# Spreading the log decays of two chunks at once, and weighing from PSUM, in a selective-scan kernel

### What is the reference?

```python
x = x + _L0_conv_ref(_gn(x), ...)
x = x + _L1_conv_ref(_gn(x), ...)
...
xs = _cross_scan(xi)                       # 4 directions of 4096 tokens
...
dt = jax.nn.softplus(dts + dtb)
decay = jnp.exp(dt * As)                   # one per token and head
xu = dt[..., None] * us
...
def step(h, inp):
    dec, xu_t, b_t, c_t = inp
    h = dec[:, :, None, None] * h + xu_t[..., None] * b_t[:, :, None, :]
    y = jnp.einsum('bkdn,bkn->bkd', h, c_t)
    return (h, y)
```

### Which lines change?

`spread_a` runs for even chunks only and writes the four halves of two chunks (128 x 1536 f16) in one instruction, in step t for chunks t+2 and t+3 where it was t+1; `r16` holds two such pairs, in the arena, and `a16` has the two halves of a chunk side by side. For VectorE's chunks (even) ScalarE writes the exponential back into its bank in place, and VectorE weighs from the bank; the bank is free again when the weighing is done. For GpSimd's chunks (odd) the exponential goes into `ee`, which has two slots where it had four.

```diff
--- before.py
+++ after.py
@@ -143,8 +143,7 @@
         dt = sb("dt", NC * R)
         aa = sb("aa", NC * R)
 
-        a16 = sb("a16", 2 * NC * R, F16)[:, :].rearrange("p (k n) -> p k n", k=2)
-        r16 = sb("r16", 2 * 2 * Q * R, F16)[:, :].rearrange("p (s k n) -> p s k n", s=2, k=2)
+        a16 = sb("a16", 2 * NC * R, F16)[:, :].rearrange("p (c k r) -> p c k r", k=2, r=R)
         rstds = sb("rstds", 4 * NBLK)[:, :].rearrange("p (i n) -> p i n", i=4)
         wsuf = sb("wsuf", NC * R)
         ecum = sb("ecum", NC * R)
@@ -152,7 +151,7 @@
         dec = sb("dec", 2 * SLOT)
 
         xT = sb("xT", L)
-        ARENA = 40660
+        ARENA = 40872
 
         arena = sb("arena", ARENA)
 
@@ -205,9 +204,10 @@
         ud = take(4 * HALF * 2 * Q, ring_at0).rearrange("p (s g k t) -> p s g k t", s=4, g=HALF, k=2)
         up = take(4 * R * DH).rearrange("p (s n) -> p s n", s=4)
         ring_at = at[0]
-        ee = take(WRING * R * Q).rearrange("p (s n) -> p s n", s=WRING)
+        ee = take(WRING // 2 * R * Q).rearrange("p (s n) -> p s n", s=WRING // 2)
         mk = take(WRING * R * Q).rearrange("p (s n) -> p s n", s=WRING)
 
+        r16 = take(2 * 4 * Q * R // 2).bitcast(F16).rearrange("p (s k n) -> p s k n", s=2, k=4)
         decf = take(NST)
 
         ch = take(4 * 4 * HALF * Q, ring_at0).rearrange("p (s k g d t) -> p s k g d t", s=4, k=2, g=HALF, d=2)
@@ -380,8 +380,8 @@
         def on_pool(o, c):
             return c % SHARE[o] == SHARE[o] - 1
 
-        def weigh_g(eng, c):
-            return eng.tensor_tensor(mk[:, c % WRING].rearrange("p (r t) -> p r t", r=R), ee[:, c % WRING].rearrange("p (r t) -> p r t", r=R),
+        def weigh_g(eng, c, decays):
+            return eng.tensor_tensor(mk[:, c % WRING].rearrange("p (r t) -> p r t", r=R), decays,
                                      gm3[:, c, :].unsqueeze(1).broadcast_to((128, R, Q)), ALU.mult)
 
         def weighed(eng, img, o, c):
@@ -820,10 +820,14 @@
 
                     def log_decay(c):
 
-                        pe.wait_ge(r_ready, n0 + (c + 1))
-                        reuse(pe, e_ready, n0, c, 2)
-
-                        for k, part in enumerate((r16[:, c % 2, 0, :], r16[:, c % 2, 1, :])):
+                        pe.wait_ge(r_ready, n0 // 2 + (c // 2 + 1))
+                        if c >= 2:
+                            if on_pool(o, c - 2):
+                                pe.wait_ge(e_ready, n0 + (c - 1))
+                            else:
+                                weighed(pe, img, o, c - 2)
+
+                        for k, part in enumerate((r16[:, c // 2 % 2, c % 2 * 2, :], r16[:, c // 2 % 2, c % 2 * 2 + 1, :])):
                             i = mm(bank[2 + c % 2][:, 0:R * Q], after16[:, :], part, start=(k == 0), stop=(k == 1))
                         i.then_inc(d_ready, 1)
 
@@ -1131,9 +1135,13 @@
 
                     def decay(c):
                         act.wait_ge(d_ready, n0 + (c + 1))
-                        if c >= WRING:
-                            weighed(act, img, o, c - WRING)
-                        ac(ee[:, c % WRING, :].rearrange("p (r t) -> p r t", r=R), bank[2 + c % 2][:, 0:R * Q].rearrange("p (t r) -> p r t", r=R), ACT.Exp).then_inc(e_ready, 1)
+                        d = bank[2 + c % 2][:, 0:R * Q]
+                        if on_pool(o, c):
+                            if c >= WRING:
+                                weighed(act, img, o, c - WRING)
+                            ac(ee[:, c // 2 % (WRING // 2), :].rearrange("p (r t) -> p r t", r=R), d.rearrange("p (t r) -> p r t", r=R), ACT.Exp).then_inc(e_ready, 1)
+                        else:
+                            ac(d, d, ACT.Exp).then_inc(e_ready, 1)
 
                     def keep_inner(c):
 
@@ -1241,7 +1249,7 @@
 
                         pool.wait_ge(e_ready, n0 + (c + 1))
                         reuse(pool, inner_ready, n0, c, WRING)
-                        weigh_g(nc.gpsimd, c).then_inc(m_pool, 1)
+                        weigh_g(nc.gpsimd, c, ee[:, c // 2 % (WRING // 2)].rearrange("p (r t) -> p r t", r=R)).then_inc(m_pool, 1)
 
 
                     def weigh_b(c):
@@ -1469,8 +1477,8 @@
 
 
                         own(v.tensor_scalar(aclip[:, :], aa[:, :], -1000.0, None, ALU.max))
-                        own(v.tensor_copy(a16[:, 0, :], aclip[:, :]))
-                        own(v.tensor_tensor(a16[:, 1, :], aclip[:, :], a16[:, 0, :], ALU.subtract))
+                        own(v.tensor_copy(a16[:, :, 0, :], rc(aclip)))
+                        own(v.tensor_tensor(a16[:, :, 1, :], rc(aclip), a16[:, :, 0, :], ALU.subtract))
 
                     SOFTPLUS = {EARLY: log_dt, EARLY + 1: one_plus, EARLY + 2: dt_and_a, EARLY + 3: a_in_halves}
 
@@ -1497,10 +1505,13 @@
                     ph.end()
 
                     def spread_a(c):
-                        reuse(dve, d_ready, n0, c, 2)
-                        v.tensor_tensor(r16[:, c % 2].rearrange("p k (t r) -> p k t r", r=R),
-                                        a16[:, :, R * c:R * c + R].unsqueeze(2).broadcast_to((128, 2, Q, R)),
-                                        tri16[:, :].rearrange("p (t r) -> p t r", r=R).unsqueeze(1).broadcast_to((128, 2, Q, R)),
+
+                        if c % 2:
+                            return
+                        reuse(dve, d_ready, n0, c + 1, 4)
+                        v.tensor_tensor(r16[:, c // 2 % 2].rearrange("p k (t r) -> p k t r", r=R),
+                                        a16[:, c:c + 2].rearrange("p c k r -> p (c k) r").unsqueeze(2).broadcast_to((128, 4, Q, R)),
+                                        tri16[:, :].rearrange("p (t r) -> p t r", r=R).unsqueeze(1).broadcast_to((128, 4, Q, R)),
                                         ALU.mult).then_inc(r_ready, 1)
 
                     def scale_u(c):
@@ -1518,7 +1529,7 @@
 
                         dve.wait_ge(e_ready, n0 + (c + 1))
                         reuse(dve, inner_ready, n0, c, WRING)
-                        weigh_g(v, c).then_inc(m_dve, 1)
+                        weigh_g(v, c, bank[2 + c % 2][:, 0:R * Q].rearrange("p (t r) -> p r t", r=R)).then_inc(m_dve, 1)
 
                     def add_inner(c):
                         q, k = divmod(c, YB)
@@ -1528,7 +1539,7 @@
 
                     v.memset(state(0)[:, :, 0:1], 0.0)
                     v.memset(state(1)[:, :, NC:SLOT], 0.0)
-                    skewed([(1, spread_a), (0, scale_u), (-1, weigh_g_main), (-5, add_inner)])
+                    skewed([(2, spread_a), (0, scale_u), (-1, weigh_g_main), (-5, add_inner)])
                     ph.end()
```

### What did one profiled run look like?

The page is one execution under the profiler, slowest core; times in us unless marked ns, Lnnn a source line. Parts: engine busy times, 40 slices in busy tenths (PEclk is TensorE's granted clock), DMA queues, the critical chain, the costliest instruction groups (busy, mean ns, idle before and its releaser), DMA issues.

```text
span 1420.2 us, 45873 instructions; the slowest of 8 cores (1408.8 to 1420.2 us)
## 1 busy us (share of the span) xinstructions
PE 1286.2 (91%) x19976; PEld 926.3 (65%) x19976; DVE 858.5 (60%) x1338; ACT 662.3 (47%) x1506; POOL 433.9 (31%) x665
## 2 busy tenths in 40 slices
PE   4999999988989988879989999999898999888897
PEld 4977873455557954547988778534555588545587
DVE  2522247959872269994553122598699523999664
ACT  2344314446664446664333443145466544566451
POOL 7000000006664116565220000000276640456650
PEclk9999999999999999999979999999999999999998
DMA  5000000001000010010010000000100000100001
GB/s 85 2 1 1 1 1 0 1 2 26 4 4 2 3 24 3 4 38 12 13 34 2 1 1 1 0 0 1 25 4 4 3 3 2 25 4 4 3 3 46
DMA packets 25734, 13.86 MB, mean 10 GB/s; under 512 B 24704, under 2 KB 25280, under 8 KB 25408
## 3 DMA queue, kind: packets, MB, share of 16 engines
q1 hardware_dynamic: 24336, 10.62, 3.7%
q10 hardware_dynamic: 1200, 0.30, 0.2%
HBM read 4.57 MB, written 3.15 MB: 5 GB/s over the span
## 4 chain that ended last, share of the span: by engine, by line
PE 72%; DVE 18%; issue 5%; ACT 2%; DMA 1%; DVEq 1%; ACTq 0%; SPq 0%; PEldq 0%
PE bank L919 9%; PE bank L668 7%; PE bank L656 7%; PE bank L902 5%; DVE r L1501 4%; PE bank L716 4%; PE bank L862 4%; PE bank L827 4%; DVE arena L1406 4%; PE bank L744 3%; PE bank L758 3%; PE bank L636 3%; PE bank L848 3%; DVE arena L1527 3%; PE bank L810 3%
## 5 line engine op out<-in xcount | busy, mean ns | idle before, releaser
L1234 POOL TENSOR_TENSOR arena<-wsuf,arena 128x96 f32<-128x96 f32 x256 | 123.4, 500 | 398.5 <-DVEq L345 398.5
L1501 DVE TENSOR_TENSOR r<-a,tri 128x768 f16<-128x768 f16 x256 | 225.1, 880 | 0.8 <-PE bank L827 0.7
L384 POOL TENSOR_TENSOR arena<-arena 128x384 f32<-128x384 f32 x128 | 149.0, 1164 | 131.6 <-ACT arena L1136 119.3
L1136 ACT ACTIVATE arena<-bank 128x384 f32<-128x384 f32 x256 | 125.7, 491 | 130.3 <-PE bank L827 129.5
L827 PE MATMUL bank<-r,after 128*128 128x384 f16 x512 | 130.5, 338 | 37.5 <-DVE r L1501 36.1
L1234 POOL TENSOR_TENSOR arena<-ecum,arena 128x96 f32<-128x96 f32 x256 | 118.2, 493 | 105.6 <-PE bank L902 93.7
L1063 ACT ACTIVATE arena<-arena 96x256 f32<-96x256 f32 x256 | 135.6, 531 | 2.7 <-DVEq L345 2.7
L1550 DVE TENSOR_TENSOR arena<-arena,bank 96x512 f32<-96x512 f32 x64 | 63.9, 998 | 120.3 <-PE bank L919 120.0
L1385 DVE COPY arena<-bank 96x384 f32<-96x384 f32 x48 | 39.3, 818 | 157.4 <-PE bank L668 157.4
L1015 ACT ACTIVATE arena<-bank,bias 128x384 f32<-128x384 f32 x144 | 83.3, 581 | 107.5 <-PE bank L656 104.3
L1406 DVE SCALAR_TENSOR_TENSOR arena<-arena,wconv 96x1024 f32<-96x1024 f32 x88 | 112.2, 1280 | 26.4 <-ACT arena L1041 23.9
(11 more groups left out here) (166 smaller groups left out, 2065.4 us busy)
## 6 DMA issues: line engine op xcount, KB each, us to landing
arena<-dec SPq DMA_DIRECT2D x4, 780.0 KB, 6.8
arena<-in_x SPq DMA_DIRECT2D x2, 1536.0 KB, 12.7
out<-arena SPq DMA_DIRECT2D x8, 384.0 KB, 3.1
cst<-in_consts SPq DMA_DIRECT2D x1, 483.0 KB, 6.2
wbc<-in_wbc SPq DMA_DIRECT2D x1, 192.0 KB, 5.8
arena<-in_W2T ACTq DMA_DIRECT2D x1, 144.0 KB, 7.9
arena<-in_W ACTq DMA_DIRECT2D x1, 144.0 KB, 14.2
w1t<-in_W1T SPq DMA_DIRECT2D x1, 144.0 KB, 14.5
```

The source lines that it names most:

```text
L384: return eng.tensor_tensor(mk[:, c % WRING].rearrange("p (r t) -> p r t", r=R), ee[:, c % WRING].rearrange("p (r t) -> p r t", r=R), gm3[: ...
L1234: return tt(own_rows(c), rc(weight)[:, c, :].rearrange("p (g r) -> p g r", g=HALF).unsqueeze(3).broadcast_to((128, HALF, RH, N)), tok3[:, ...
L1501: v.tensor_tensor(r16[:, c % 2].rearrange("p k (t r) -> p k t r", r=R), a16[:, :, R * c:R * c + R].unsqueeze(2).broadcast_to((128, 2, Q, R ...
```

### How long did it take before?

| | before |
|---|---|
| median of 3 runs (lowest to highest) | 1418.72 us (1416.87 to 1422.66) |
| profiled execution: its own time; span of its slowest core | 1421.99 us; 1420.2 us |
| spans of the 8 cores | 1408.8 to 1420.2 us |
| busy share PE, DVE, ACT, POOL | 91%, 60%, 47%, 31% |
| `spread_a` (L1501), busy; mean of one | 225.1 us in 256; 880 ns |
| the same, mean in 540 to 620 us (second order); in 340 to 410 us (first order) | 901 ns; 784 ns |
| `scale_u` (L1510), mean in 540 to 620 us | 342 ns |
| VectorE's weighing (L384), mean in 540 to 620 us | 660 ns |
| 524 to 632 us (second order, first image): busy PE, DVE, ACT, POOL | 90.39, 107.12, 71.19, 66.45 us |
| chain of waits in 365 to 378 us (first order, first image): its shares | PE L848 25.5%, L862 23.1%, L827 22.6%, L810 21.9%, issue 7.5% |

### Did it help?

Run time went down by 1.5%.

| | before | after |
|---|---|---|
| median of 4 runs (lowest to highest) | 1420.69 us (1416.87 to 1422.75) | 1398.78 us (1397.39 to 1401.49) |
| ratio, 95% interval | | 0.9851 (0.9821 to 0.9881) |
| profiled execution: its own time; span of its slowest core | 1421.99; 1420.2 us | 1397.39; 1395.6 us |
| chunk loops in order of time (median of 8 cores) | 95.7, 106.5, 96.4, 106.3 us | 95.3, 95.9, 94.9, 97.1 us |
| spreads: mean of one; busy per core | 923 ns; 236.4 us | 971 ns; 124.2 us |

A chunk loop is taken from the start of its first spread to the start of its last `inner` matmul. The four loops are together 21.7 us shorter (404.9 to 383.2), and the kernel 21.9 us: the whole gain lies there, and 19.8 of it in the two second orders. The spreads' figures are means over all eight cores.

The account below looks back on a forecast made before the run. VectorE was taken to bound the second scan order's chunk loops, TensorE the first's. From 1418.7 us, 25 us off the second orders and 4 us of added costs gave 1398 us, range 1384 to 1415.

Parts of the forecast that it names:

- 25 us off the second orders: Chunk loops of the second scan order, one per image: 0.8 x 16 x 2 = 25 us saved.
- its own rates, 6.71 and 5.8: Second scan order: four chunks take 6.71 us before the change and were forecast at 5.8 us after.
- the first orders' 0 to 3 us: Chunk loops of the first scan order: nearly no gain, 0 to 3 us, as TensorE runs almost without a break.
- VectorE bounds the second order, TensorE the first: Chunk loops, two scan orders per image: VectorE busy throughout the second, 6.71 us for four chunks; TensorE sets the first's pace.
- The hold-up falls from 1.4 to 0.8 us for four chunks: Second order's spreads: stretching by GpSimd falls from 1.4 to about 0.8 us, with two chances instead of four.
- TensorE's pace is 5.56 us for four chunks, and VectorE stays the limit at 5.8: Second order after the change: 5.8 us for four chunks, not far below 5.56, TensorE's rate in the first order.
- Weighing from PSUM loses its hold-up: VectorE's weighing in the second order: one operand read from PSUM, so it should lose its 0.19 us of stretching.
- New coupling and a later start, 4 us: All four loops: TensorE's next even decay awaits VectorE's weighing; first log decay 0.4 us later per loop; 4 us in all.

### Why was the prediction right, and where it missed?

The main cause: in the kernel before, VectorE's spread instructions were held up while GpSimd ran its 1.00 us weighing (1.35 us in place of 0.54), 43.8 us per core in the two second orders, which VectorE bound (98.2 us over all four loops). With the paired spread 2.6 us are left there (4.0 in all), and a second order fell from 106.4 to 96.5 us on average, where TensorE is the limit; so of these 41 us 19.8 came back. Cutting only GpSimd's weighing to a sixth in the kernel before took the spreads from 898 to 588 ns and the kernel to 1393.75 us; pairing alone took it to 1398.64 us, as the full change did (1398.78).

- **The time.** 1398 us was forecast with a range of 1384 to 1415. The direction, the place and the time came out right, while several terms behind the time were mis-sized and cancelled; that part is luck (25 us off the second orders and 4 us of costs were forecast, 19.8 us off the second orders and 1.9 off the first were measured). The sum took 0.8 us off four chunks (25 us) where its own rates, 6.71 and 5.8, differ by 0.9 (29 us), and it left the first orders' 0 to 3 us out.
- **VectorE bounds the second order, TensorE the first: right.** The second orders gave 10.6 and 9.2 us, the first 0.4 and 1.5. Forecast were 25 and 0 to 3 us in all. Four chunks of a second order did lose 0.8 us (6.70 to 5.90 on the mean of all cores); but the first chunks of each of these loops now take 0.6 us more and the last ones 1.1 and 1.4 us more, so 19.8 us are left.
- **The hold-up falls from 1.4 to 0.8 us for four chunks: this step failed.** I reasoned by the number of chances. Two spreads of 978 ns on average against a free 940 leave 0.08 us. What counted was what becomes of a spread that meets GpSimd's weighing. Of those that began 0.20 to 0.25 us after the start of a GpSimd weighing, right behind a VectorE weighing, 191 of 192 were held up in the kernel before (0.80 us on average) and none of 100 after. With pairing alone it was none of 83. With the pair cut into two instructions in the same place it was all of 30, 76.3 us were held up instead of 4.0, and the kernel took 1403.71 us, 12.7 less than the kernel before on its chip where the whole pair gives 21.9. So at this start the large instruction goes ahead and GpSimd waits, which it can afford: it had 24.2 us of idle time in 60 of the second order before. Size alone is no protection, though. With pairing alone, all 53 paired spreads that began 0.05 to 0.10 us after GpSimd's weighing were held up by 0.81 us, in the first orders; and of small spreads made two chunks ahead (with the weighing from PSUM), none of the 74 in the second orders that began from 0.05 us ahead of the start of GpSimd's weighing to 0.10 us behind it was. The Trainium skill, "SBUF — State Buffer", section "SBUF: two separate sides", says that a VectorE instruction with two SBUF inputs and a GpSimd instruction that reads SBUF exclude each other for the full instruction. The 0.81 us by which a spread is held up and the 2.00 us that the weighing takes agree with that; the same sentence gives precedence to whichever starts first, and the starts of the records do not show that: after the change the weighing of 2.00 us starts 0.19 us ahead of the spread that goes first.
- **TensorE's pace is 5.56 us for four chunks, and VectorE stays the limit at 5.8: mis-sized, and the limit was the other engine.** The 5.56 us was a single step of the first order; on the mean of all cores its four chunks took 5.85 and 5.89 us. TensorE's own sequence runs in 2.55 us for two chunks, 5.10 for four, and its pauses make the rest. With VectorE's need at 4.97 + 0.08 = 5.05 us, it was TensorE with its pauses that set 5.90 us after the change. So the smaller hold-up gave nothing beyond what was forecast: one miss covered the other.
- **Weighing from PSUM loses its hold-up: right as to the instruction** (638 to 545 ns in 545 to 605 us), but it is not a separate gain: alone it brought the kernel to 1405.68 us, on top of the pairing nothing.
- **New coupling and a later start, 4 us.** The later start is there: `scale_u` of the third chunk comes 0.6 to 0.7 us later in each loop, for a forecast 0.4 before the first log decay. The coupling (TensorE's next log decay waits for VectorE's weighing) was not seen: the first orders came out no longer, and the chain of 545 to 605 us has no VectorE in it. With the paired spread made one chunk ahead instead of two, the kernel took 1406.88 us and the chain ran through spread, weighing and log decay; the coupling is real, and the lead of two chunks keeps the spread off it. For single spreads the longer lead gave nothing (1408.34 against 1405.68 us with a lead of one, intervals overlapping).

Left open: what decides which of the two engines goes first, as neither the size nor the start in the records does alone; why PSUM weighing alone moves the spreads to a milder place; and what causes TensorE's pauses of 0.4 to 1.0 us, 12.2% of the chain in 545 to 605 us after the change. The pauses of over 0.25 us come after every 256th record of TensorE or a multiple of it (316 of 316 in the chunk loops), but no kernel with fewer TensorE instructions was run.

### What carries over to other kernels?

Where VectorE instructions are now and then longer by nearly the length of a GpSimd instruction, count that time, loop by loop: it pays only where VectorE sets the pace (43.8 of 98.2 us per core here). It can be larger than what a shorter instruction list saves (0.07 us per merged pair). Merging the small instructions that meet the other engine's into one large one can shift the waiting to an engine with idle time; look in the trace whether it did, as a large one can be held up too (53 of 53 at one start). Make the merged instruction early enough that its full length is off the path to the next engine. And take the next limit from an average over many steps, not from one: a single step of four chunks showed 5.56 us, the loop 5.87.

### What was unexpected of the hardware?

A spread of 128x768 f16 that started 0.20 to 0.25 us after GpSimd's weighing waited 0.8 us; one of 128x1536 at that start did not wait, and the weighing took 2.0 us in place of 1.0; at 0.05 to 0.10 us the large one waited as well (0.81 us). Instructions of VectorE with one operand in PSUM kept their length before and after (scaling 342 and 352 ns, addition 1310 and 1305), and the weighing from PSUM took 545 ns beside GpSimd. Held-up time appears in no wait of the profile: no spread has idle time before it, only its own record is longer. And TensorE, with no semaphore to wait for, paused 0.4 to 1.0 us at multiples of 256 of its records, while 13 blocks of 16,384 bytes of instructions were loaded for 3292 records.
